# Softplus's cubic from three exponentials, summed by TensorE; one more of 16 C products on GpSimd

### What is the reference?

```python
dlt = jax.nn.softplus(dlt)
dA = dlt[..., None] * A_log[None, :, :, None, :]
phi = jnp.exp(-jnp.cumsum(dA, axis=3))
dbx = dlt[..., None] * jnp.swapaxes(b, 2, 3)[:, :, None] * xs[..., None]
h = phi * jnp.cumsum(dbx / (phi + 1e-12), axis=3)
y = jnp.einsum('bkdln,bknl->bkdl', h, c) + Ds[None, :, :, None]
```

### What does the change do?

For the runs from the third on, ScalarE makes e, e²/2 and e³/3 as three exponentials of -|x|, -2|x| - ln 2 and -3|x| - ln 3. TensorE sums them with the identity and its negative in the PSUM bank of the C rows, at state 1, and the logarithm goes to a tile of its own instead of that bank. VectorE's `log1p` moves from state 2 to state 3 and reads the cubic from PSUM. GpSimd's product for the cubic is left out there, and GpSimd takes the product of state 13 with C, which VectorE had. A table of constants that was 128 equal columns is one column, spread as it is read.

```diff
-BY_POOL = (0, 1, 2, 3, 4, 7, 10, 11, 14, 15)
-BY_DVE = (5, 6, 8, 9, 12, 13)
+BY_POOL = (0, 1, 2, 3, 4, 7, 10, 11, 13, 14, 15)
+BY_DVE = (5, 6, 8, 9, 12)
+CUBIC_SUM_AT = 1
-CUBIC_AT, LOG1P_AT, DLT_AT, CUMSUM_AT, UX_AT = 3, 2, 3, 4, 13
+CUBIC_AT, LOG1P_AT, DLT_AT, CUMSUM_AT, UX_AT = 3, 3, 3, 4, 13
...
-                    if r + 1 < RUNS and n == slot(r, FIRST_CUBIC_AT, CUBIC_AT):
-                        cubic(r + 1)
+                    if r == 0 and n == FIRST_CUBIC_AT:
+                        cubic(1)
...
+                def softplus_powers(r):
+                    act.wait_ge(sp_abs.sem, sp_abs.at(b, r + 1))
+                    act.wait_ge(dlt_ready.sem, dlt_ready.at(b, r))
+                    f(u(TL, PC), u(CS[r % 2], PC), ACT.Exp, scale=-2.0, bias=small(HALF, 128)).then_inc(sp_powers.sem, 1)
+                    f(u(TW, PC), u(CS[r % 2], PC), ACT.Exp, scale=-3.0, bias=small(THIRD, 128)).then_inc(sp_powers.sem, 1)
+                    softplus_exp(r)
...
                     if in_c_bank(r):
-                        act.wait_ge(*product(b, (r - 2) * NSTATE + BY_DVE[-1]))
-                    f(log_at(r), u(CS[r % 2], PC), ACT.Ln, bias=small(ONE, 128)).then_inc(sp_ln.sem, 1)
+                        act.wait_ge(dlt_ready.sem, dlt_ready.at(b, r))
+                    f(LNB[:, :] if in_c_bank(r) else log_at(r), u(CS[r % 2], PC), ACT.Ln, bias=small(ONE, 128)).then_inc(sp_ln.sem, 1)
...
-                                softplus_exp(r + 1)
-                                softplus_square(r + 1)
+                                if r == 0:
+                                    softplus_exp(1)
+                                    softplus_square(1)
+                                else:
+                                    softplus_powers(r + 1)
                                 softplus_ln(r + 1)
...
+                def cubic_sum(r):
+
+                    pe.wait_ge(sp_powers.sem, sp_powers.at(b, 2 * (r - 1)))
+                    pe.wait_ge(sp_exp.sem, sp_exp.at(b, r + 1))
+                    terms = ((ident, CS[r % 2]), (w("minus_ident"), TL), (ident, TW))
+                    for c0, cw in PC_CUTS:
+                        for k, (lhs, at) in enumerate(terms):
+                            last = mm(PS[:, C_BANK + c0 // 512, 0:cw], lhs, u(at + c0, cw), start=(k == 0),
+                                      stop=(k == 2))
+                    last.then_inc(cubic_psum.sem, 1)
+
...
                     if t >= LAG:
                         add_y(t - LAG)
+                    if n == CUBIC_SUM_AT and in_c_bank(r + 1):
+                        cubic_sum(r + 1)
...
                 def log1p(r):
-                    dve.wait_ge(sp_cubic.sem, sp_cubic.at(b, r + 1))
                     dve.wait_ge(sp_ln.sem, sp_ln.at(b, r + 1))
-                    v.scalar_tensor_tensor(out=log_at(r), in0=log_at(r), scalar=LOG_MARGIN, in1=u(TW, PC),
+                    if in_c_bank(r):
+                        dve.wait_ge(cubic_psum.sem, cubic_psum.at(b, r - 1))
+                        log, cubic = LNB[:, :], two_banks(C_BANK)
+                    else:
+                        dve.wait_ge(sp_cubic.sem, sp_cubic.at(b, r + 1))
+                        log, cubic = log_at(r), u(TW, PC)
+                    v.scalar_tensor_tensor(out=log_at(r), in0=log, scalar=LOG_MARGIN, in1=cubic,
                                            op0=ALU.add, op1=ALU.min).then_inc(sp_log1p.sem, 1)
```

More of the change, by code:

```diff
@@ L61 @@
 FIRST_CUBIC_AT, FIRST_LOG1P_AT, FIRST_DLT_AT, FIRST_CUMSUM_AT = 5, 5, 6, 7
-CUBIC_AT, LOG1P_AT, DLT_AT, CUMSUM_AT, UX_AT = 3, 2, 3, 4, 13
+CUBIC_AT, LOG1P_AT, DLT_AT, CUMSUM_AT, UX_AT = 3, 3, 3, 4, 13
+LN_2, LN_3 = 0.6931471805599453, 1.0986122886681098
 LN_1E12 = 27.631021115928547
@@ L76, in kind @@
     return 0 if i == 0 else (2 if i == n - 1 else 1)
-PACK = [("ident", 128), ("gmean", C), ("mean96", C), ("sum96", C), ("mean192", 128), ("dev_a", 128), ("dev_b", 64), ("minus_mean", 128),
+PACK = [("ident", 128), ("gmean", C), ("mean96", C), ("sum96", C), ("minus_ident", 128), ("mean192", 128), ("dev_a", 128), ("dev_b", 64), ("minus_mean", 1),
         ("w1", 2 * C), ("w2", 2 * C), ("in_a", 128), ("in_b", 128), ("z_a", 128), ("z_b", 64),
@@ L140, in build @@
         SM = sb("small", [128, 128])
+        LNB = sb("softplus_log", [128, PC])
         CARRY = SM[:, 0:NSTATE]
@@ L218, in build @@
         CT = 104
+        HALF, THIRD = 103, 119
         EPS5, ONE, CUBB, CUBC, LEAST = 120, 121, 122, 123, 124
@@ L299, in build @@
                 ("dt_psum", RUNS), ("dt_raw", RUNS), ("softplus_abs", RUNS), ("softplus_exp", RUNS),
-                ("softplus_square", RUNS), ("softplus_ln", RUNS), ("softplus_quadratic", RUNS),
-                ("softplus_cubic", RUNS), ("softplus_log1p", RUNS), ("dlt", RUNS), ("dlt_cumsum", RUNS),
+                ("softplus_square", 2), ("softplus_ln", RUNS), ("softplus_quadratic", 2),
+                ("softplus_cubic", 2), ("softplus_log1p", RUNS), ("dlt", RUNS), ("dlt_cumsum", RUNS),
                 ("dlt_x", RUNS)))
+        sp_powers, cubic_psum = sig("softplus_powers", 2 * (RUNS - 2)), sig("softplus_cubic_psum", RUNS - 2)
         a_ready, g_ready, gu_ready, b_full, v_ready, scanned, y_added = (
@@ L1003, in _ @@
                     pe.wait_ge(za_sb.sem, za_sb.at(b, h + 1))
-                    half_plane([(w("dev_a"), cut(XS[0])), (w("minus_mean"), cut(RD))], 128, 3 * h, h, dev_psum)
+                    half_plane([(w("dev_a"), cut(XS[0])), (w("minus_mean").broadcast_to([128, 128]), cut(RD))], 128, 3 * h, h, dev_psum)
                 for h in range(2):
                     pe.wait_ge(yd_ready.sem, yd_ready.at(b, h + 1))
-                    half_plane([(w("dev_b"), cut(RD)), (w("minus_mean")[:, 0:64], cut(XS[0]))], 64, 3 * h, h, dev_psum)
+                    half_plane([(w("dev_b"), cut(RD)), (w("minus_mean").broadcast_to([128, 64]), cut(XS[0]))], 64, 3 * h, h, dev_psum)
                 pe.wait_ge(low_zero.sem, low_zero.at(b))
@@ L1037, in _ @@
             v.memset(small(ONE, 128), 1.0)
+            v.memset(small(HALF, 128), -LN_2)
+            v.memset(small(THIRD, 128), -LN_3)
             v.memset(small(CUBB, 128), -0.75 * CUB_SCALE)
@@ L1346 @@
     P("ident", np.eye(128, dtype=np.float32))
+    P("minus_ident", -np.eye(128, dtype=np.float32))
     same = (np.arange(C)[:, None] // 3 == np.arange(C)[None, :] // 3)
@@ L1354 @@
     P("dev_b", np.concatenate([eye64, eye64]) - np.float32(1 / 192))
-    P("minus_mean", np.full((128, 128), -1 / 192, np.float32))
+    P("minus_mean", np.full((128, 1), -1 / 192, np.float32))
     P("w1", l0["w1"].T)
```

### Where does the old version spend its time?

How to read it: one execution, slowest core, us unless ns; L and a number is a source line. 1 busy time by engine, 2 the same in 40 slices (tenths; PEclk the granted TensorE clock), 3 DMA queues, 4 the chain that set the end, 5 groups by cost and what they waited for, 6 DMA issues and landing times.

```text
span 5271.4 us, 52141 instructions
## 1 busy us (share of the span) xinstructions
PE 3660.5 (69%) x12456; PEld 1762.8 (33%) x12456; DVE 4409.1 (84%) x3865; ACT 3594.6 (68%) x4568; POOL 3816.9 (72%) x2252
## 2 busy tenths in 40 slices
PE   7766666668776666666877666666688766666668
PEld 4322222224532222222453222222245322222224
DVE  5499999995549999999554999999955499999995
ACT  4578888872457888887255788888624588888862
POOL 3199999991319999999132999999913199999981
PEclk9889999999888999999988899999998899999999
DMA  0122222220012222222001222222100122222210
GB/s 26 41 74 74 78 74 76 76 69 9 8 41 74 73 78 75 76 77 68 9 8 44 72 78 75 78 75 76 62 16 1 44 72 78 75 78 75 77 61 7
DMA packets 120206, 307.58 MB, mean 58 GB/s; under 512 B 24196, under 2 KB 24196, under 8 KB 118628
## 3 DMA queue, kind: packets, MB, share of 16 engines
q1 hardware_dynamic: 119428, 300.40, 18.9%
q10 hardware_dynamic: 448, 3.54, 0.2%
HBM read 290.87 MB, written 5.90 MB: 56 GB/s over the span
## 4 chain that ended last, share of the span: by engine, by line
issue 31%; PE 26%; DVE 24%; ACT 17%; POOL 1%; DVEq 1%; ACTq 1%; DMA 0%; SPq 0%; POOLq 0%
DVE work L1265 12%; PE psum L764 12%; DVE psum L1251 7%; ACT work L683 5%; ACT work L669 4%; PE psum L954 3%; PE psum L993 2%; ACT L669 2%; PE psum L827 2%; PE psum L936 2%; ACT small L681 1%; PE psum L811 1%; PE psum L919 1%; PE psum L898 1%; ACT work L601 1%
## 5 line engine op out<-in xcount | busy, mean ns | idle before, releaser
L471 POOL TENSOR_TENSOR work<-work 128x768 f32<-128x768 f32 x1152 | 2078.5, 1821 | 49.1 <-ACT work L683 49.1
L954 PE MATMUL psum<-work,packed_weights 128*128 128x512 f32 (+1 forms) x4608 | 1800.3, 516 | 122.8 <-DVE work L1226 31.3
L936 PE MATMUL psum<-b_c_split_rows,state_selectors 96*128 96x512 bf16 x3168 | 815.9, 343 | 1262.5 <-DVE work L1265 1123.6
L669 ACT ACTIVATE work<-work,neg_a 128x768 f32<-128x768 f32 x1152 | 1013.1, 927 | 670.3 <-PE psum L954 668.1
L486 POOL TENSOR_TENSOR work<-work,c_rows_spread 128x768 f32<-128x768 f32 x720 | 1322.1, 1836 | 202.7 <-DVE work L1265 202.1
L1265 DVE TENSOR_TENSOR_SCAN work<-work,small,psum 128x768 f32<-128x768 f32 x768 | 1389.3, 1809 | 42.5
L683 ACT ACTIVATE work<-work,small,neg_a 128x768 f32<-128x768 f32 x1152 | 1147.5, 1023 | 24.2
L1251 DVE TENSOR_TENSOR psum<-work,psum 128x768 f32<-128x768 f32 x1152 | 1084.3, 941 | 66.3 <-POOL work L471 61.5
L954 PEld LDWEIGHTS psum<-work,packed_weights 128*128 128x128 f32 x4608 | 831.5, 201 | 893.8 <-issue 754.5
L936 PEld LDWEIGHTS psum<-b_c_split_rows,state_selectors 96*128 96x128 bf16 x3168 | 201.0, 100 | 1855.1 <-DVE work L1265 1571.5
L1265 DVE TENSOR_TENSOR_SCAN work<-work,psum 128x768 f32<-128x768 f32 x384 | 671.4, 1748 | 7.6 <-ACT work L669 1.8
(11 more groups left out here) (154 smaller groups left out, 3541.0 us busy)
## 6 DMA issues: line engine op xcount, KB each, us to landing
c_rows_spread<-c_rows SPq DMA_DIRECT2D x1440, 192.0 KB, 3.4
b_c_split_rows<-work SPq DMA_DIRECT2D x48, 144.0 KB, 3.6
scan_input<-in_x SPq DMA_DIRECT2D x4, 864.0 KB, 6.4
out<-work ACTq DMA_DIRECT2D x4, 864.0 KB, 4.8
c_rows<-dt_and_c_rows SPq DMA_DIRECT2D x4, 576.0 KB, 5.0
packed_weights<-in_pack SPq DMA_DIRECT2D x1, 1139.5 KB
work<-in_xpw SPq DMA_DIRECT2D x4, 258.0 KB, 2.7
b_c_split_rows<-in_masks SPq DMA_DIRECT2D x4, 236.2 KB
```

Source lines behind the costliest of these rows:

```text
L471: nc.gpsimd.tensor_tensor(ring(G, t), ring(G, t), u(UX[r % 2], PC), ALU.mult)\
L669: f(ring(A, t), u(DL[r % 2], PC), ACT.Exp, scale=NA[:, k:k + 1]).then_inc(a_ready.sem, 1)
L936: last = mm(PS[:, bank + c0 // 512, 0:cw], spread, PBC[:, 2 * which + s, at + c0:at + c0 + cw], start=True, stop=True)
L954: last = mm(PS[:, Y_BANK + c0 // 512, 0:cw], ident, ring(A, t)[:, c0:c0 + cw], start=(n == 0), stop=(n == NSTATE - 1), skip_group_check=True)
```

### How long did it take before?

| | |
|---|---|
| median of 3 runs | 5275.95 us (5270.82 to 5278.44) |
| profiled execution, its own time | 5273.18 us |
| its span in the trace | 5271.4 us |
| TensorE, matmuls | 3660.5 us, 69% |
| VectorE | 4409.1 us, 84% |
| ScalarE | 3594.6 us, 68% |
| GpSimd | 3816.9 us, 72% |

### Faster or slower?

Change in run time: +1.2%.

The changed kernel takes 5340.17 us (median of 4 runs, 5337.51 to 5341.12) against 5274.62 us before: 1.0123 times as long, 95% interval 1.0106 to 1.0141. The forecast was 5320 us, in a range of 5240 to 5350.

A forecast was written before the change was run, and what follows sets the result against it. The prediction took VectorE to bound the kernel, busy for 53.41 of 54 us, and summed 5276 - 54 + 13 + 86 = 5321 us. It predicted 5320 us, 8 times in 10 between 5240 and 5350, slower at 0.68.

The forecast's parts named there:

- VectorE loses a product: State 13's multiplication to the next scan: without the product about 0.75 us go, over 72 runs 54 us.
- log1p loses time directly before the step that reads it: VectorE at state 3: log1p, moved from state 2, loses an estimated 0.2 us in each of 64 runs, 13 us.
- the block stalls VectorE: 12 matmuls behind state 1's Y addition delay piece 4's B; VectorE stands still about 1.35 us in 64 runs, 86 us.
- GpSimd would keep up: GpSimd, busy for 51.26 of 54 us: its load stays, as one product comes and the cubic's product goes.

### Why was the prediction right?

The time rose as forecast, 66 us where 45 had been summed, and by the mechanism forecast. (The scan stages consist of 72 runs with one piece for each of 16 states. For each piece TensorE spreads the row of B, VectorE multiplies by it and scans, and TensorE adds the result to Y.) The main cause of the measured outcome is the cubic's sum, which costs 75.8 us: 12 matmuls that stand as one block of 4.03 us between a Y addition and the next spread of B in TensorE's order. VectorE needs that B at the end of its scan of state 3 and stands still for it, then again for the Y addition behind it, once in each of the 64 runs that have a sum. Taking the same 12 matmuls apart, four behind each of three states, made the changed kernel 77 us faster (5263.51 us), faster than the kernel before; and giving the product of state 13 back to VectorE left the wait untouched (VectorE waits for B for 68.5 us, in the changed kernel 68.6, of which some 26 are at the images' starts; the kernel took 5371.95 us).

The forecast was a sum of three terms: VectorE loses a product, log1p loses time directly before the step that reads it, and the block stalls VectorE. They can be set beside the runs. The measure is the stretch from an image's second run to its last scan, as a mean of four images: 882.45 us in the kernel before, 872.05 with the product of state 13 moved to GpSimd alone, 878.9 with log1p at state 3 as well, 879.95 with the cubic summed by TensorE as well, four matmuls behind each of three states, and 898.9 in the changed kernel. Four times the differences:

| step | forecast, us | measured, us |
|---|---|---|
| product of state 13 leaves VectorE | -54 | -41.6 |
| log1p moves to state 3 | +13 | +27.4 |
| cubic on TensorE, in three portions | not in the sum | +4.2 |
| the sum as one block | +86 | +75.8 |
| together | +45 | +65.8 |

The 4.2 us are not clear of the spread: they are four times 1.05 us, and the images of one execution differ by 3 to 4 us in this stretch. The forecast's sum is 21 us too low: the product gave 12 us less, log1p cost 14 more, and the stall, 10 us less than forecast, made up for a part.

**The stall, forecast at 1.35 us a run, was nearly right.** The forecast had the spread of B end 6.0 us after the one for the piece before began (739.7 from 733.67), and the Y addition 7.3 us after it. In the changed kernel they end 5.99 and 7.27 us after it (751.34 and 752.62 from 745.35). The measured mean is 75.8 / 64 = 1.18 us. The rows read for the forecast were of a run that starts from zero, whose scans take 1.75 us; in runs that take up a carried state (that at the end of the 768 positions before) a scan takes 1.81 us and VectorE comes to the B later: there the trace of the changed kernel shows a wait of VectorE's multiplication for B of 0.57 us instead of 0.86.

```profile
698.36 0.96 DVE L1286 TENSOR_TENSOR psum<-work,psum 128x768 f32<-128x768 f32 x1 [0.57 <-PE psum L951]
```

Of the 75.8 us, 42 are waits for B and 15.5 waits for the Y addition. Most of the rest is not idle time in the profile: VectorE is busy for 13.7 us more than with the sum in three portions (4382.1 against 4368.4 us, 3795 instructions in both). That fits the start-to-start times, where a 0.94 us operation takes only 0.85 us when nothing holds the next one up.

The Trainium skill's page "TensorE: Matmul & The Clock Gate" states, in the section "The mechanism", that matmuls start and end in program order. The trace agrees: the scan that the spread of B waits for ended at 747.93, and its matmuls began at 750.85, behind the block of 4.03 us that had begun at 746.98.

**The product's gain, forecast at 0.75 us a run, was too large.** The stretch holds 68 of the 72 products, so it measures 41.6 / 68 = 0.61 us. The forecast let the next scan start when the multiplication's 0.94 us are over, instead of 1.71 us after its start. It starts 1.06 us after the multiplication's start in runs with a carried state and 0.97 us in the others, so the forecast fits only the others: 0.65 or 0.74 us are saved. The few us that are still missing were not traced. That GpSimd would keep up was right: even with the cubic still on it, at 917 of 934 us busy, VectorE waited for it only four times in an image's scan stage, three of them before the second run.

**The price of log1p's place, forecast at 0.2 us a run, was the term most off.** It is 27.4 / 64 = 0.43 us. Away from state 2, log1p no longer fills the gap between a multiplication and its scan, so only 0.65 to 0.74 us are saved there; before its reader it costs 0.98 us. That makes 0.24 to 0.33 us. VectorE's waits for C also grow, from 12.9 to 16.7 us over the whole trace, 0.06 us a run. The rest, up to 0.13 us a run, stays open.

What the forecast did not see is how the change's halves stand to each other: the product on GpSimd without the rest of the change is worth 43 us (5232.32 us), and moving the cubic is not what makes it possible.

### What carries over to other kernels?

An engine with some 30% of its time free can still hold up the engine that bounds the kernel: what counted here is the longest unbroken block in its order ahead of the next thing that the bounding engine needs. Put new work on such an engine in portions that fit the slack of each step; here 4 us in one place of each of 64 runs cost 76 us in all, and in three portions about 4 at most. And when a change gives work away to make room on another engine, try the gain without that exchange first.

### What did the runs show of the hardware?

The cost of a VectorE instruction depends on its neighbours. Behind an instruction that it doesn't read, a 0.94 us operation takes 0.85 us from start to start (the multiplication at 722.01 and the product at 722.86, before). A scan that reads the multiplication in front of it starts 0.97 us after it (745.21 and 746.18, after), or 1.06 us in runs with a carried state (734.33 and 735.39, after). So an independent operation between two dependent ones costs 0.65 to 0.74 us in this kernel, not its 0.94, and moving it out gives back only so much. The Trainium skill's page "VectorE: DVE Perf Modes" says, in "Rules for kernel authors", "Minimize op *count*, not sems". The trace does not quite bear that out: with the same 3793 instructions, moving log1p from between a multiplication and its scan to just before its own reader, which makes two more dependent pairs in each of 64 runs, cost 27 us, some 15 to 21 of them by the start-to-start times.

GpSimd was busy for 98% of an image's scan stage (917.34 of 933.70 us), and after the stage's start VectorE waited for it once, for 0.2 us.
